# Half of layer norm's sum of squares moved from TensorE to ScalarE and VectorE

## The diff under test

In the first 16 of 32 channel chunks (SC = 16) the self product is dropped. ScalarE squares these chunks of a tile into fp32 (`sqx`), VectorE adds the 16 chunks up (`sqs`, 128 channels x 128 tokens), and one fp32 matmul of `sqs` with a column of ones gives a column of partial sums in the bank of the self products. The chain adds that column to the masked sum of the diagonal (`sa`). Two of the four weight buffers `wcol` change places with the other two, as the squares use their room in the first stage, and the loads wait accordingly.

```diff
+SC = 16
-        wcol = [at(f"wcol{i}", [128, DC * 128], BF16, (178.53125, 186.53125, 154.53125, 162.53125)[i])
+        wcol = [at(f"wcol{i}", [128, DC * 128], BF16, (154.53125, 162.53125, 178.53125, 186.53125)[i])
                 for i in range(4)]
+        sqx = [at(f"sqx{i}", [128, SC * 128], F32, 178.53125 + 8 * i) for i in range(2)]
+        sqs = [at(f"sqs{i}", [128, 128], F32, 88.5 + 0.5 * i) for i in range(2)]
...
             for i in range(NW):
+                if i == 0:
+                    e.wait_ge(t_kv, 24)
                 if i == 2:
-                    e.wait_ge(t_kv, 24)
+                    e.wait_ge(v_sx, TSB)
...
                 e.wait_ge(v_ssx, it + 1)
+                e.scalar_tensor_tensor(sa, gr_ps[it % 2][:, 128:129], 1.0 / D, ssx, ALU.mult, ALU.add
+                                       ).then_inc(v_sa, 1)
+                e.wait_ge(v_sa, it + 1)
                 e.wait_ge(v_nm, it + 1)
-                e.scalar_tensor_tensor(nv, nm, nm, ssx, ALU.mult, ALU.subtract).then_inc(v_nv, 1)
+                e.scalar_tensor_tensor(nv, nm, nm, sa, ALU.mult, ALU.subtract).then_inc(v_nv, 1)
...
+            def square_sums(it):
+
+                e.wait_ge(s_sx, it + 1)
+                if it >= 2:
+                    e.wait_ge(t_kv, it - 1)
+                e.tensor_reduce(sqs[it % 2][:], sqx[it % 2][:].rearrange("p (c n) -> p n c", c=SC), AX.X, ALU.add
+                                ).then_inc(v_sx, 1)
+
...
+            square_sums(0)
+            square_sums(1)
...
             for it in range(TSB):
                 chain(it)
+                if it + 2 < TSB:
+                    square_sums(it + 2)
...
+            def squares(it):
+
+                b = it // 2
+                if b == 0:
+                    e.wait_ge(d_x0[0], 16)
+                    e.wait_ge(d_x0[1], 16)
+                else:
+                    block_landed(e, b)
+                if it >= 2:
+                    e.wait_ge(v_sx, it - 1)
+                e.activation(sqx[it % 2][:].rearrange("p (c n) -> p c n", c=SC),
+                             Xv[:, xslot(b), 0:SC, it % 2 * 128:it % 2 * 128 + 128], AF.Square).then_inc(s_sx, 1)
+
+            squares(0)
+            squares(1)
...
                 e.activation(stat[:, S + 6:S + 7], stat[:, S + 5:S + 6], AF.Sqrt, scale=1.0 / KVR
                              ).then_inc(s_t1, 1)
+                if it + 2 < TSB:
+                    squares(it + 2)
...
-                e.matmul(kv_ps[i2][:, 512:512 + KVH], xs, w_kva_bf[:, w + KVH:w + KVP], start=first, stop=last)
-                return e.matmul(gr_ps[i2][:, 0:128], xs, xs, start=first, stop=last)
+                i = e.matmul(kv_ps[i2][:, 512:512 + KVH], xs, w_kva_bf[:, w + KVH:w + KVP], start=first, stop=last)
+                if c >= SC:
+                    i = e.matmul(gr_ps[i2][:, 0:128], xs, xs, start=(c == SC), stop=last)
+                if last:
+                    e.wait_ge(v_sx, it + 1)
+                    i = e.matmul(gr_ps[i2][:, 128:129], sqs[i2][:], ones_f32[:, 0:1], start=True, stop=True,
+                                 skip_group_check=True)
+                return i
...
                 if n < 2:
-                    e.wait_ge(v_ssx, TSB - 1 + n)
+                    e.wait_ge(v_sa, TSB - 1 + n)
```

More of the change, by code:

```diff
@@ L162, in build_program @@
         v_ssx, v_nm, v_nv, s_sd, v_r, v_u = (sem(n) for n in ("v_ssx", "v_nm", "v_nv", "s_sd", "v_r", "v_u"))
+        s_sx, v_sx, v_sa = sem("s_sx"), sem("v_sx"), sem("v_sa")
         v_ssu, s_t1, v_d, v_rd, v_s, v_kvn = (sem(n) for n in ("v_ssu", "s_t1", "v_d", "v_rd", "v_s", "v_kvn"))
@@ L356, in gpsimd_program @@
                 if t == 1:
-                    chunk_done(e, 16)
+                    chunk_done(e, 18)
                 else:
@@ L400, in chain @@
                 ssu, t1, d, rd, s = (stat[:, S + k:S + k + 1] for k in range(5, 10))
+                sa = stat[:, S + 11:S + 12]
                 t = (it + 8) % TSB
```

## What the kernel has to compute

```python
def _layernorm(x, axis=-1, eps=1e-5):
    m = jnp.mean(x, axis=axis, keepdims=True)
    v = jnp.var(x, axis=axis, keepdims=True)
    return (x - m) / jnp.sqrt(v + eps)

kv = hidden_states @ w_kva            # hidden_states = _layernorm(x)
k_c, k_rope = (kv[..., :KVR], kv[..., KVR:])
k_c = rmsnorm(k_c, g_kva)
q_c = rmsnorm(hidden_states @ w_qa, g_qa)
# attention over 32 heads of q_c, k_c, k_rope; @ w_o
x = x + attention(xn) + einsum('bti,oi->bto', xn, U * S @ V.T)
```

## Baseline

| what | value |
|---|---|
| median of 3 timed runs | 3836.09 us (3672.39 to 3882.66) |
| the profiled execution's own time | 3322.95 us |
| its span, slowest core | 3321.3 us |
| granted TensorE clock by core in the profiled execution | 0.997 to 0.998 |
| busy: TensorE, VectorE, ScalarE | 97%, 51%, 49% |
| 200 to 300 us: TensorE, VectorE, ScalarE busy | 100.00, 41.95, 12.16 us |
| 200 to 300 us: share of the DMA engines | 0.73 |

### Its profile

How to read it: one execution, slowest core, us unless ns; L and a number is a source line. 1 busy time by engine, 2 the same in 40 slices (tenths; PEclk the granted TensorE clock), 3 DMA queues, 4 the chain that set the end, 5 groups by cost and what they waited for, 6 DMA issues and landing times.

```text
span 3321.3 us, 59155 instructions; the slowest of 8 cores (3318.0 to 3321.3 us)
## 1 busy us (share of the span) xinstructions
PE 3209.2 (97%) x20889; PEld 1544.9 (47%) x20889; DVE 1688.2 (51%) x2260; ACT 1643.6 (49%) x2004; POOL 135.1 (4%) x183
## 2 busy tenths in 40 slices
PE   5999999999999999999999999999999999999999
PEld 4888644444444444444444444444444433444444
DVE  1444712147667666766766676667667773000000
ACT  0111100067777777777777777777777772000000
POOL 1000000000000000000000000000000000000000
PEclk9999999999999999999999999999999999999999
DMA  9966063311221220220221212202202246576651
GB/s 155 168 108 104 7 97 75 53 20 24 23 23 16 31 23 12 27 31 12 23 28 19 23 15 31 23 12 28 29 12 23 34 106 149 121 143 140 149 133 58
DMA packets 166762, 191.98 MB, mean 58 GB/s; under 512 B 107728, under 2 KB 130512, under 8 KB 159568
## 3 DMA queue, kind: packets, MB, share of 16 engines
q0 software_dynamic: 131760, 130.17, 28.4%
q1 hardware_dynamic: 34720, 58.02, 5.8%
HBM read 285.29 MB, written 24.64 MB: 93 GB/s over the span
## 4 chain that ended last, share of the span: by engine, by line
PE 87%; ACT 5%; DVE 3%; issue 3%; DMA 1%; POOL 0%; another core or an unknown queue 0%; ACTq 0%; DVEq 0%; POOLq 0%
PE sps L1054 13%; PE sps L871 12%; PE avps L899 11%; PE fps L809 8%; PE sps L882 7%; PE fps L932 7%; PE fps L975 6%; PE fps L943 5%; ACT PT L736 4%; PE sps L752 4%; PE sps L751 3%; PE sps L1062 3%; PE fps L956 3%; PE fps L753 2%; DVE acc L533 1%
## 5 line engine op out<-in xcount | busy, mean ns | idle before, releaser
L533 DVE TENSOR_TENSOR acc<-acc,PT 128x1024 f32<-128x1024 f32 x896 | 1096.8, 1224 | 447.8 <-ACT PT L736 430.6
L736 ACT ACTIVATE PT<-sps,grow 128x1024 bf16<-128x1024 f32 x1024 | 1101.8, 1110 | 397.9 <-PE sps L882 357.1
L871 PE MATMUL sps<-qnopeT,knopeT 128*128 128x512 bf16 x2048 | 555.9, 378 | 68.3 <-ACT PT L736 62.3
L899 PE MATMUL avps<-PT,V1h 128*128 128x512 bf16 x2048 | 604.0, 378 | 0.3 <-ACT PT L736 0.3
L871 PEld LDWEIGHTS sps<-qnopeT,knopeT 128*128 128x128 bf16 x2048 | 180.2, 97 | 364.8 <-issue 203.3
L751 PE MATMUL sps<-w_kva_bf,X 128*128 128x290 bf16 x1024 | 296.0, 289 | 33.7 <-DMA X<-xb 27.9
L975 PEld LDWEIGHTS fps<-wkvb,k_cnT 128*128 128x128 bf16 x4096 | 250.4, 98 | 165.3 <-issue 105.9
L975 PE MATMUL fps<-wkvb,k_cnT 128*128 128x128 bf16 x4096 | 313.4, 220 | 0.6 <-ACT V1h L726 0.6
L882 PE MATMUL sps<-qropeM,ropeP 64*128 64x512 bf16 x2048 | 310.0, 381 | 0.0
L752 PE MATMUL sps<-w_kva_bf,X 128*128 128x290 bf16 x1024 | 298.5, 291 | 0.0
L629 DVE TENSOR_TENSOR stage<-sps,xres 128x512 f32<-128x512 f32 x64 | 44.3, 692 | 498.3 <-PE sps L1062 276.6
(11 more groups left out here) (134 smaller groups left out, 2447.6 us busy)
## 6 DMA issues: line engine op xcount, KB each, us to landing
X<-xb POOLq DMA_DIRECT2D x15, 2048.0 KB, 24.6
wo<-w_o POOLq DMA_DIRECT2D x7, 4096.0 KB, 30.6
wcol<-wcols POOLq DMA_DIRECT2D x20, 1024.0 KB, 9.0
xres<-x SPq DMA_DIRECT2D x64, 256.0 KB, 3.8
out<-stage SPq DMA_DIRECT2D x64, 256.0 KB, 3.1
wqn<-w_qb POOLq DMA_DIRECT2D x32, 384.0 KB, 9.1
wkvb<-w_kvb POOLq DMA_DIRECT2D x32, 256.0 KB, 7.6
qropeM<-qrot SPq DMA_DIRECT2D x64, 128.0 KB, 2.3
```

The costliest lines, as they stand in the source:

```text
L533: e.tensor_tensor(a[:], a[:], PT[g % 4][:], ALU.add).then_inc(v_add, 1)
L736: e.activation(PT[g % 4][:], s_ps[g % 2][:], AF.Exp, scale=SCALE, bias=grow[:, h % 2:h % 2 + 1]).then_inc(s_exp, 1)
L871: e.matmul(s_ps[gg % 2][:, v * 512:v * 512 + 512], knopeT[h % 2][:, k:k + 128], qnopeT[h % 2][:, q], start=True, stop=False)
L899: i = e.matmul(av_ps[qc][:], V1h[h % 2][:, k:k + 128], PT[g % 4][:, u * 512:u * 512 + 512], start=(p == 0 and u == 0), stop=(p == 15 and u ...
```

## Forecast, written ahead of the run

TensorE's tile time was taken to bound the projection stage: 0.88 less 0.3 us leaves 0.6 us a tile, about 16 us over 28 tiles, less 3 to 4 us at the end: 12 us, scaled to 14; 3820 us, range 3650 to 3885.

## On the chip

Run time stayed within half a per cent, down by 0.31%.

| | before | after |
|---|---|---|
| median of 10 timed runs | 3324.56 us | 3313.27 us |
| median of the undisturbed ones (6 and 7 runs) | 3322.92 us | 3312.84 us |
| lowest to highest | 3322.38 to 3882.66 us | 3311.28 to 3679.75 us |
| ratio, 95% interval | | 0.9969 (0.9958 to 0.998) |
| profiled execution, span of the slowest core | 3321.3 us | 3309.7 us |

The kernel became 0.3% faster, some 10 us.

The account below looks back on a forecast made before the run.

Parts of the forecast that it names:

- the level: Whole kernel: 12 us less in the profiled execution, scaled by 3836/3323 to 14 us in the timed runs, giving 3820 us.
- The price of a dropped product: TensorE, projection stage: dropping 16 products of 128 columns at 0.43 ns a column frees about 0.88 us a tile.
- The column: TensorE, each projection tile: the new fp32 column matmul's load and short product cost 0.2 to 0.5 us, say 0.3 us.
- The end of the stage: Last four projection tiles: three more VectorE sums push the centring chain back some 6.6 us, losing 3 to 4 us.
- The strongest case against: VectorE, projection tiles: strided sum costs twice to three times its price, 4.7 + 5.5 us exceed the tile; near 3855 us.

## Afterwards

### Why the prediction was right or wrong

**The mechanism was right, the net size close in part by luck, the absolute time wrong.** The main cause of the measured gain is that TensorE, which sets the pace of the 32 tiles of the first stage, has 16 matmuls of 128 columns less in each. With those products taken out and nothing put in their place the kernel took 3298.95 us, 26.0 us less than the kernel before beside it (3324.90 us). The fp32 column takes 5.7 us of that back (3304.69 us with products out and column in), and the squares and sums on ScalarE and VectorE another 10.1 us: the changed kernel gains 10.1 us in all (3322.92 to 3312.84 us). The prediction forecast 12 us in the profiled execution, whose span fell by 11.6 us, from 3321.3 to 3309.7 us.

**The step that failed: the level.** The prediction took its 12 us from the rows of one profiled execution, and then put them on the median of the three timed runs then known, 3836 us. So it gave 3820 us with a range of 3650 to 3885 us, about as wide as those three runs lie apart, and the measured 3313.27 us, the median of all ten runs, is far below it. The runs showed another level: the median of all ten runs of the kernel before is 3324.56 us. The profile had given it already, 3322.95 us at a granted clock of 0.998; with the same 12 us off, it gives 3311 us.

**The price of a dropped product: right.** The forecast counted columns, 0.88 us a tile, and not the 219 ns records, which overlap. With the products taken out the tile went from 10.02 to 9.155 us, 0.87 us less.

**The column: too dear in the forecast.** It was put at 0.3 us a tile from an fp32 load of 0.21 us and a 128-column product of 0.32 us. A tile with it took 9.345 us, 0.19 us more than without it, which over 30 tiles is the 5.7 us measured. The records of its two loads and matmuls (189 and 236 ns each) add up to far more, as they overlap with their neighbours.

**The end of the stage: mis-sized, by way of VectorE's sum.** The forecast saw that three sums would stand among the centring additions of the last tiles, and put the loss at 3 to 4 us; it was 8 to 10 us. It took 2.2 us for a sum from an addition of 4,096 neighbouring elements. The sum took 3.67 us, because it reads fp32 elements 512 bytes apart: reading neighbouring elements it took 2.29 us. So three sums held VectorE for 11.0 us in place of 6.6 us. The forecast also looked for the loss at one wait alone, that for the last normalised tile (3.2 us before). The longer waits were others: TensorE, early by then, waited 1.9 us for a bank of keys to be read and 5.5 us ahead of the query projection, where it waited for neither before, and ran its next eight products at a lower clock, 1.7 us more. With the last three tiles done as in the kernel before, without squares, sums or column, the kernel took 3306.74 us and those two waits vanished. With products and sums out there was neither wait, so it is the sums, and not TensorE's early arrival, that made them; ScalarE's squares came and went with the sums in these runs, but TensorE waited for VectorE alone. That the shorter sum alone would have kept the loss at 3 to 4 us is not shown: in the kernel where it took 2.29 us ScalarE's square took 3.69 us in place of 1.91 us, VectorE waited for it, and the time stayed at 3313.41 us.

**Luck.** The column was too dear by some 3 us and the end of the stage too cheap by 5 to 6 us, and the forecast counted the gain on 28 tiles where 30 have it. These errors partly cancelled, so 12 us came close to the measured 10 us for partly wrong reasons.

**The strongest case against: near, and not met.** It needed the strided sum to cost two to three times 2.2 us, so that VectorE would outlast the tile. It cost 1.7 times that, and VectorE still idled 0.4 to 0.8 us in each 9.345 us tile in the middle of the stage: TensorE waited for VectorE in the last tiles alone.

### What to carry to other kernels

Work moved off the pacing engine must fit at the busiest point of the engine that takes it, not on the average: here it cost nothing that shows in 29 tiles and 8 to 10 us in the last three, and leaving these three alone was worth 6 to 8 us. Price a sum by a row with the same stride and type, not by element count alone; and when a stride is moved to another engine, price it there. Put a forecast on the level of the execution that its rows were read from (here 3323 us at a granted clock of 0.998), or say why another level should hold.

### What the hardware showed that was not expected

- Stride is paid on whichever side has it. VectorE's reduction over 2,048 fp32 elements took 3.67 us reading at a stride of 512 bytes and 2.29 us reading neighbours; ScalarE's square into the same buffer took 1.91 us writing neighbours and 3.69 us writing at a stride of 64 bytes. The Trainium skill, SBUF — State Buffer, section "Door 1: The DMA port swizzle", says that accesses which leave a 16-byte line each time pay a penalty; both strides here do that, and both measurements agree (1.6 and 1.9 times). No run here tries a stride within such a line.
- A wait costs more than its length. After 5.5 us of waiting the first eight query products took 3.57 us where they had taken 1.89 us without a wait, and the granted clock of the stretches shows why (length, then busy us of TensorE, its weight loads, VectorE, ScalarE and GpSimd, then the granted clock, the share of the DMA engines and GB/s):

```profile
350.00:360.00 10.00, 4.83 (x49) 3.92 (x46) 9.96 (x7) 0.00 (x0) 1.05 (x2) 0.87 0.62 103
360.00:370.00 10.00, 8.41 (x36) 3.71 (x37) 9.15 (x24) 1.55 (x5) 0.00 (x0) 0.79 0.62 107
370.00:380.00 10.00, 6.48 (x29) 3.39 (x28) 9.56 (x20) 3.06 (x9) 0.00 (x0) 0.83 0.01 2
380.00:390.00 10.00, 10.00 (x48) 4.51 (x46) 8.88 (x3) 0.60 (x1) 0.00 (x0) 1.00 0.00 0
```

  The share below 1.00 is time at the lower of the clock's two levels, 1.2 in place of 2.4 GHz, after TensorE had been idle: some 1.7 us on the first eight products. The loads then in flight (DMA share 0.62) are not needed to explain it: after a later wait of 3.5 us, at a share of 0.01 and a clock of 0.83, 32 such products took 7.91 us, and the next 32, at a clock of 1.00, took 7.07 us.
- The first two tiles gain nothing: tile 2 starts when its data land, between 65.5 and 70.1 us in all kernels, with or without the products.
